# Moving the key bias from TensorE to VectorE, and the sum of the key's two parts to GpSimd

## The diff under test

The bias bk is loaded as rows on all 128 partitions, and the constants for the bias matmul are gone (two memsets, five small VectorE instructions). `project_kv` loses its seventh matmul. ScalarE copies the values and signals; VectorE adds bk to the keys on their way out of the bank into `k_sb`, which frees the bank. From SBUF, ScalarE makes relu(-k), then relu(k) in place, then exp(-relu(-k)); GpSimd adds the two parts. `sum_state` waits for GpSimd's semaphore in place of the bank's.

```diff
 # TensorE
-                        pe.matmul(M[bank][:], xt[:, ec, t * P:t * P + P], w[:, ec], start=(k == 0), stop=False)
+                        mm = pe.matmul(M[bank][:], xt[:, ec, t * P:t * P + P], w[:, ec], start=(k == 0),
+                                       stop=(k == 3 * EC - 1))
                         k += 1
-                pe.matmul(M[bank][:, 0:E], ones_r[:], bk_parts[:], start=False, stop=True).then_inc(m_filled, 1)
+                mm.then_inc(m_filled, 1)
-            def sum_state(h, kv_drained):
+            def sum_state(h):
-                pe.wait_ge(m_drained, kv_drained)
+                pe.wait_ge(k_made, h.at(NT, NT))
 # ScalarE, keys_values(h, t, mu)
                 act.activation(v_sb[:, t, :, 0:P], M[bank][:, E:2 * E].rearrange("p (c m) -> p c m", c=EC),
-                               ACT.Identity)
-                after(act, m_drained, u - 1)
-                act.activation(exp_k[:, t % 2], M[bank][:, 0:E], ACT.Relu, scale=-1.0,
-                               bias=ones[:, 0:1]).then_inc(relu_k_made, 1)
+                               ACT.Identity).then_inc(v_taken, 1)
+                act.wait_ge(m_drained, u + 1)
+                after(act, k_made, h.at(NT, t - 1))
+                act.activation(exp_k[:, t % 2], k_sb[:, t], ACT.Relu, scale=-1.0).then_inc(relu_k_made, 1)
                 act.wait_ge(relu_k_made, h.at(NT, t + 1))
+                act.activation(k_sb[:, t], k_sb[:, t], ACT.Relu)
                 act.activation(exp_k[:, t % 2], exp_k[:, t % 2], ACT.Exp, scale=-1.0).then_inc(exp_k_made, 1)
 # VectorE; called at the same places as before
-            def make_k(h, t, mu):
+            def key_rows(h, t, mu):
                 _, bank = mu.take()
-                dve.wait_ge(exp_k_made, h.at(NT, t + 1))
-                dve.tensor_tensor(k_sb[:, t], exp_k[:, t % 2], M[bank][:, 0:E], ALU.max).then_inc(m_drained, 1)
+                dve.wait_ge(v_taken, h.at(NT, t + 1))
+                dve.tensor_tensor(k_sb[:, t], M[bank][:, 0:E], bk_all[:], ALU.add).then_inc(m_drained, 1)
 # GpSimd
+            def make_k(h, t):
+                pool.wait_ge(exp_k_made, h.at(NT, t + 1))
+                pool.tensor_tensor(k_sb[:, t], exp_k[:, t % 2], k_sb[:, t], ALU.add).then_inc(k_made, 1)
                 pool.tensor_tensor(r1[:, 1], var1[:, 1], minus_half[:], ALU.pow).then_inc(r1_made, 1)
+                if h.n < NH - 2:
+                    make_k(h.ahead(2), 2)
+                    make_k(h.ahead(2), 3)
                 pool.tensor_tensor(r1[:, 0], var1[:, 0], minus_half[:], ALU.pow).then_inc(r1_made, 1)
             def half(h):
+                if h.n < NH - 2:
+                    make_k(h.ahead(2), 0)
+                    make_k(h.ahead(2), 1)
                 power1(h)
```

More of the change, by code:

```diff
@@ L134, in block_kernel @@
         ones = sb("ones", [P, P])
-        ones_r = sb("ones_r", [P, P], F32R)
         head_mask = sb("head_mask", [P, HB, HD])
@@ L160, in block_kernel @@
         b1_lo = sb("b1_lo", [P, HC])
-        bk_parts = sb("bk_parts", [P, E], F32R)
-        bk_last = sb("bk_last", [2, E])
-        row_sign = sb("row_sign", [2, 1])
+        bk_all = sb("bk_all", [P, E])
         bv_all = sb("bv_all", [P, E])
@@ L236, in block_kernel @@
         wo_raw = y2[:, 0, 0:EC, :]
-        bk_row = y2[0:2, 1, NT - 1, :]
         w1_raw = g[:, 0:4, :].rearrange("p a s -> p (a s)")
@@ L263, in block_kernel @@
         exp_k_made = sem("exp_k_made")
+        v_taken = sem("v_taken")
+        k_made = sem("k_made")
         state_summed = sem("state_summed")
@@ L355, in _ @@
             pool.memset(ones[:], 1.0).then_inc(setup_made, 1)
-            pool.memset(f32(ones_r[:]), 1.0).then_inc(setup_made, 1)
-            pool.memset(f32(bk_parts[:]), 0.0).then_inc(setup_made, 1)
             pool.memset(minus_half[:], -0.5).then_inc(setup_made, 1)
@@ L361, in _ @@
             pool.memset(head_mask[:], 1.0).then_inc(setup_made, 1)
-            pool.wait_ge(setup_made, 7)
+            pool.wait_ge(setup_made, 5)
             pool.affine_select(out=ident[:], in_=ident[:], compare_op=ALU.not_equal, fill=1.0, base=0,
@@ L367, in _ @@
                                pattern=[[-HD, HB], [0, HD]], channel_multiplier=1).then_inc(setup_made, 1)
-            pool.wait_ge(setup_made, 9)
+            pool.wait_ge(setup_made, 7)
             pool.affine_select(out=head_mask[:], in_=head_mask[:], compare_op=ALU.is_ge, fill=0.0, base=HD - 1,
@@ L379, in rows_plus_bo @@
                 rows.then_inc(x_bo_made, 1)
+            def make_k(h, t):
+                pool.wait_ge(exp_k_made, h.at(NT, t + 1))
+                pool.tensor_tensor(k_sb[:, t], exp_k[:, t % 2], k_sb[:, t], ALU.add).then_inc(k_made, 1)
+            for t in range(NT):
+                make_k(Half(0), t)
+            for t in range(NT):
+                make_k(Half(1), t)
             pool.wait_ge(rows_loaded, 48)
@@ L619, in _ @@
                 project_q(Half(0), c, fu)
-            pe.wait_ge(prep, PREP_BK)
             pe.wait_ge(w_lo_made, 2)
@@ L629, in _ @@
             project_q(Half(1), 1, fu, at_hi, at_lo)
-            sum_state(Half(0), NT)
+            sum_state(Half(0))
             for t in range(NT):
@@ L640, in _ @@
             mm.then_inc(t_filled, 1)
-            sum_state(Half(1), 2 * NT)
+            sum_state(Half(1))
             assert tu.k == T_PRO and mu.k == M_PRO and fu.k == F_PRO
@@ L696, in half @@
                         project_kv(t, mu)
-                    kv_drained = mu.first + mu.k
                 pe.wait_ge(z_made, h.at(NT, NT))
@@ L706, in half @@
                 if near:
-                    sum_state(h.ahead(2), kv_drained)
+                    sum_state(h.ahead(2))
                 pe.wait_ge(t_drained, h_turned)
@@ L847, in _ @@
             act.dma_start(vec[:], vectors).then_inc(vec_loaded, 16)
-            act.dma_start(bk_row, bk.rearrange("(a e) -> a e", a=1).to_broadcast([2, E])).then_inc(bk_loaded, 16)
+            act.dma_start(bk_all[:], bk.rearrange("(a e) -> a e", a=1).to_broadcast([P, E])).then_inc(bk_loaded, 16)
             act.wait_ge(setup_made, SETUP)
@@ L1128, in _ @@
             done(dve.tensor_copy(gc2[:, :, 1], vec[:, VEC["c2"][0]:VEC["c2"][0] + HC]))
+            assert steps[0] == PREP_VEC
             dve.wait_ge(bk_loaded, 16)
[L1130 to L1140, removed]
             dve.wait_ge(w_loaded[1], 16)
@@ L1168, in _ @@
             sum_abs(0, w1_raw, 0, HC // 2)
-            make_k(Half(0), 0, mu)
+            key_rows(Half(0), 0, mu)
             sum_abs(0, w1_raw, HC // 2, HC)
-            make_k(Half(0), 1, mu)
+            key_rows(Half(0), 1, mu)
             sum_abs(1, w2_raw, 0, HC // 2)
-            make_k(Half(0), 2, mu)
+            key_rows(Half(0), 2, mu)
             sum_abs(1, w2_raw, HC // 2, HC)
-            make_k(Half(0), 3, mu)
+            key_rows(Half(0), 3, mu)
             settled()
@@ L1191, in _ @@
             round_w(0, w1_raw)
-            make_k(Half(1), 0, mu)
+            key_rows(Half(1), 0, mu)
             clip_w(w1_raw)
-            make_k(Half(1), 1, mu)
+            key_rows(Half(1), 1, mu)
             floor_w(w1_raw, w1_t[:].rearrange("p c h -> p (c h)"))
             done(dve.tensor_copy(c1_parts[:, :, 0], vec[:, VEC["c1"][0]:VEC["c1"][0] + EC]))
-            make_k(Half(1), 2, mu)
+            key_rows(Half(1), 2, mu)
             settled()
@@ L1201, in _ @@
             assert steps[0] == PREP_TERN1
-            make_k(Half(1), 3, mu)
+            key_rows(Half(1), 3, mu)
             dve.wait_ge(w_loaded[2], 16)
@@ L1253, in half @@
                 if near:
-                    make_k(h.ahead(2), 0, mu)
+                    key_rows(h.ahead(2), 0, mu)
                 if h.n >= 2:
@@ L1261, in half @@
                 if near:
-                    make_k(h.ahead(2), 1, mu)
+                    key_rows(h.ahead(2), 1, mu)
                 if late:
@@ L1280, in half @@
                     if near:
-                        make_k(h.ahead(2), t, mu)
+                        key_rows(h.ahead(2), t, mu)
                 stats_drained = tu.first + tu.k
@@ L1382, in _ @@
                                   ALU.mult).then_inc(last_out_made[0], 1)
[L1386 to L1392, removed]
+SETUP = 9
+PREP_VEC = 4
+PREP_ABS = 9
+PREP_TERN1 = 16
+PREP_END = 18
+PREP_TERN2 = 25
 ROUND = 1.5 * 2 ** 23
```

## The program it belongs to

```python
def feature_map(x): return elu(x) + 1.0
q = feature_map(x @ Wq.T + bq)
k = feature_map(x @ Wk.T + bk)
v = x @ Wv.T + bv
KV = einsum('bhsd,bhsm->bhmd', k, v)              # per batch and head, over all 1024 rows
Z = 1.0 / (einsum('bhsd,bhd->bhs', q, k.sum(axis=2)) + 1e-06)
attn = einsum('bhsd,bhmd,bhs->bshm', q, KV, Z) @ Wo.T + bo
x = layernorm(x + attn)
h = layer_norm(gelu(layer_norm(x) @ ternary(w1).T + b1))
x = layernorm(x + h @ ternary(w2).T + b2)
```

## Where the time went without the edit

| what | value |
|---|---|
| median of three executions | 638.34 us |
| the profiled execution: its time, its span | 637.35 us, 635.6 us |
| TensorE matmul (PE) busy | 596.8 us, 94% |
| VectorE (DVE) busy | 529.3 us, 83% |
| ScalarE (ACT) busy | 384.0 us, 60% |
| GpSimd (POOL) busy | 388.7 us, 61% |
| chain of work that ended last | PE 70%, DVE 18%, POOL 5%, issue 4%, ACT 2% |
| bias matmuls (line 532) | 64, 279 ns median |
| value copy out of the M bank (line 817) | 64, 383 ns mean |
| granted TensorE clock, share of full speed | 0.986 |

### One profiled run, no edit

The page is one execution under the profiler, slowest core; times in us unless marked ns, Lnnn a source line. Parts: engine busy times, 40 slices in busy tenths (PEclk is TensorE's granted clock), DMA queues, the critical chain, the costliest instruction groups (busy, mean ns, idle before and its releaser), DMA issues.

```text
span 635.6 us, 12091 instructions
## 1 busy us (share of the span) xinstructions
PE 596.8 (94%) x3878; PEld 525.2 (83%) x3878; DVE 529.3 (83%) x1335; ACT 384.0 (60%) x657; POOL 388.7 (61%) x557
## 2 busy tenths in 40 slices
PE   4996999999999999999999999999999999998795
PEld 3784688988888898888889888888889888886685
DVE  5766787879998789888898799887898798778786
ACT  6633847567584756757574775757477575604461
POOL 1405218369393857849395774939576592974873
PEclk9997999999999999999999999999999999999798
DMA  8401000010202020110202011020200101000002
GB/s 292 163 1 34 33 34 29 7 35 9 93 1 99 0 69 30 37 62 0 99 0 97 2 50 49 0 99 0 99 0 34 35 1 68 0 34 2 15 19 101
DMA packets 8385, 29.09 MB, mean 46 GB/s; under 512 B 1058, under 2 KB 1444, under 8 KB 8100
## 3 DMA queue, kind: packets, MB, share of 16 engines
q1 hardware_dynamic: 8208, 28.71, 12.9%
q10 hardware_dynamic: 148, 0.02, 0.0%
HBM read 20.33 MB, written 8.39 MB: 45 GB/s over the span
## 4 chain that ended last, share of the span: by engine, by line
PE 70%; DVE 18%; POOL 5%; issue 4%; ACT 2%; DMA 1%; DVEq 0%; ACTq 0%; SPq 0%; POOLq 0%
PE M L609 17%; PE F L591 15%; PE T L506 10%; PE F L518 7%; PE M L530 7%; PE state L543 4%; PE T L557 4%; PE T L569 4%; DVE y L1040 3%; DVE z L1061 3%; DVE st L1044 3%; DVE q_t L968 2%; DVE st L1021 1%; DVE g_lo L1095 1%; POOL mean_rows L405 1%
## 5 line engine op out<-in xcount | busy, mean ns | idle before, releaser
L1095 DVE SCALAR_TENSOR_TENSOR g_lo<-g,vec,g_hi 128x512 fp32r<-128x512 f32 x128 | 119.7, 937 | 31.4 <-ACT g_hi L835 30.9
L830 ACT ACTIVATE g<-F,b_all,step 128x512 f32<-128x512 f32 x128 | 99.6, 778 | 76.0 <-PE F L591 73.2
L609 PE MATMUL M<-w_t,g_hi 128*128 128x256 f32 x496 | 125.9, 291 | 1.9 <-DVE g_lo L1095 1.6
L609 PE MATMUL M<-w_t,g_lo 128*128 128x256 f32 x496 | 122.9, 283 | 0.0
L591 PE MATMUL F<-at_hi,w_t 128*128 128x512 f32 x256 | 107.1, 418 | 0.0
L434 POOL TENSOR_TENSOR r<-var,minus_half 128x4 f32<-128x4 f32 x16 | 17.5, 1091 | 143.8 <-DVE var L1053 143.8
L591 PE MATMUL F<-at_lo,w_t 128*128 128x512 f32 x256 | 101.2, 395 | 0.0
L609 PEld LDWEIGHTS M<-w_t,g_hi 128*128 128x128 f32 x496 | 94.4, 190 | 3.9 <-DVE g_lo L1095 2.0
L609 PEld LDWEIGHTS M<-w_t,g_lo 128*128 128x128 f32 x496 | 94.7, 191 | 1.2
L1021 DVE BATCH_NORM_STATS2 st<-T 128x6 f32<-128x512 f32 x128 | 87.4, 686 | 4.4 <-PE T L506 4.4
L835 ACT ACTIVATE g_hi<-g,vec 128x512 fp32r<-128x512 f32 x128 | 89.7, 713 | 0.0
(11 more groups left out here) (168 smaller groups left out, 1471.2 us busy)
## 6 DMA issues: line engine op xcount, KB each, us to landing
xt_raw<-in_x_turned SPq DMA_DIRECT2D x16, 512.0 KB, 3.7
x_bo<-in_x SPq DMA_DIRECT2D x16, 512.0 KB, 3.3
out<-y SPq DMA_DIRECT2D x15, 512.0 KB, 2.9
g<-in_w SPq DMA_DIRECT2D x2, 1024.0 KB, 8.8
attn<-in_wkv SPq DMA_DIRECT2D x1, 512.0 KB, 4.6
out<-y SPq DMA_DIRECT2D x2, 256.0 KB, 2.0
y<-in_wq SPq DMA_DIRECT2D x1, 256.0 KB, 2.8
y<-in_wo SPq DMA_DIRECT2D x1, 256.0 KB, 12.0
```

What stands on the lines that cost most here:

```text
L609: mm = pe.matmul(rows[:, 0:E], part[:, h.par, j, t * P:t * P + P], w2_t[:, j], start=(j == 0 and part is g_hi), stop=(j == HC - 1 and part ...
L830: act.activation(g[:, j], F[bank][:], ACT.Gelu, scale=step[:, 0:1], bias=b1_all[:, j:j + 1]).then_inc(gelu_made, 1)
L1095: dve.scalar_tensor_tensor(g_lo[:, h.par, j], g[:, j], vcol("g2", j), f32(g_hi[:, h.par, j]), ALU.mult, ALU.subtract).then_inc(g_lo_made, 1)
```

## Measured

The edit cost 5.2% of the run time.

The kernel after takes 672.38 us (median of 6), the kernel before 639.01 us in the same series: a ratio of 1.0515, 95% interval 1.0486 to 1.0544. The change makes the kernel 33 us slower. The profiled execution took 671.74 us, its span is 669.9 us.

What follows compares the result with a forecast made beforehand. TensorE, busy 94% of the span, was taken to bound the kernel. 638.3 + 29 (chain ahead of `feed_1`) - 3 (bias matmuls) + 2 (prologue) = 666 us, range 648 to 682.

Steps and rivals of the forecast that it cites:

- the main term: Ahead of `feed_1`: a longer chain through VectorE, ScalarE and GpSimd starts it about 2.1 us later in 14 halves, 29 us.
- The prologue: Before the loop: the same serial chain of eight tiles costs some 2 us more than the dropped preparation saves.
- held up in the middle of its powers: GpSimd in each half: runs late behind the keys, but idles before the next half; no time added to the sum.
- The bias matmuls: 64 matmuls in `project_kv`: at most 7.7 us gained; TensorE recovers those of tiles 0 and 1, 0.24 us a half, 3 us.
- The strongest way to the other side: At `sum_state` and `hi_parts`: existing work fills the waits, 7.7 us gained, 631 us; chance of over 0.5% faster 0.06.

## Looking back

### Why the prediction came out right, and where its terms were off

The forecast was 666 us, slower, in a range of 648 to 682; the kernel after took 672.38 us against 639.01 before, ratio 1.0515. The direction, the place and the mechanism of the main term were right. The prologue, a side term, was mis-sized by a factor of three. The forecast was 28 us more than before, 33 were measured.

**The main cause.** A serial chain ahead of `feed_1` (the first feed-forward product) cost 28.75 of the 34 us. The keys of tiles 2 and 3 now pass through VectorE (bank to SBUF), ScalarE (relu, relu, exp), GpSimd (add), and between the tiles stands the value copy that VectorE's next tile waits for. The chain stands ahead of `sum_state` (keys times values) and, on ScalarE, ahead of `hi_parts`, both of which TensorE needs before `feed_1`. The prediction said 2.1 us later in each of 14 halves, 29 us. The two traces give 28.75 us for the stretch from the transposes of z to `feed_1`: 1.8 to 1.95 us in 13 of the halves, and 3.5 in one, where `sum_state` also ran at the lower TensorE clock. So a half was forecast a little too dear, and the nearly exact sum owes some 1.6 us to that clock, which the prediction didn't have.

That the length and the place of the chain cost, and not the added work, is shown by three runs. With the value copy of tile 3 moved ahead of tile 2's key operations, and all work kept, the kernel took 659.33 us, 13 us less. With relu(k) and GpSimd's add left out as well it took 644.06 us, and the stretch from z to `feed_1` was back at 4.78 us, from 6.60 (4.65 before). With all work kept, and the keys moved behind `hi_parts` with `sum_state` behind two blocks of `feed_1`, every second half of the loop took 36.9 us, against 38.4 in the kernel after and 36.8 before; the other halves lost time elsewhere, below. In the kernel after, a tile costs the chain 0.31 to 0.45 us from the start of each ScalarE operation to the next, and 0.49 us of idle ScalarE for the hand-over to VectorE and back.

The Trainium skill says in "Trainium Architecture — The Big Picture", section "Inside one NeuronCore", that each engine has its own instruction stream and that engines meet only through semaphores. The trace agrees: `hi_parts` on ScalarE, which needs nothing from the keys, started 0.72 us behind the transposes of z before (315.05 against 314.33) and 3.85 us behind them after (337.29 against 333.44), because the key operations stand ahead of it in ScalarE's program.

**GpSimd.** The prediction said that GpSimd, held up in the middle of its powers, would run late but lose nothing, as it idles before the next half. In the kernel after that is so: with the adds left out the kernel took 665.23 us, 7 us less, not 33. But it holds only as long as VectorE has slack. When the keys were put behind `hi_parts`, and `sum_state` and VectorE's `make_kv` (the state made ready for attention, in every second half) were moved later, `feed_1` came 3.4 us sooner and the kernel still took 674.65 us. VectorE waited 61.8 us for rows that GpSimd makes behind the keys, some 4.3 us in each half of the loop; the halves without `make_kv` took 36.9 us all the same, those with it 41.4 us. Without the adds that order took 654.13 us, its halves 36.8 and 38.0 us. So the adds cost 3.4 us in a half with `make_kv` and 0.1 us in one without. The rest of the extra time in the halves with `make_kv` was not separated. The chain of waits, which gives GpSimd 43%, is no measure of what its new work costs: 5% of it is the new adds, the rest is work that GpSimd did before.

**The bias matmuls.** The prediction put them at 7.7 us at most and 3 us in effect, because those of tiles 2 and 3 stand ahead of a wait for z. The wait is there: TensorE stood 0.42 to 0.44 us for z in a half of the loop before and 0.64 to 0.65 after, which takes up nearly all of the 0.24 us. In the whole kernel the traces give 1.8 us less from `feed_1` to the next `project_o` and 0.3 us less from there to z, 2.1 us together. With the bias matmuls alone left out, the kernel took 637.13 us against 639.06, a ratio of 0.9985 with 1 in its interval. So the gain side is some 2 us where 3 were forecast, and as a time of its own it can't be told from nothing.

**The prologue is the term that was mis-sized.** The prediction put the chain of eight tiles there at "some 2 us more" than the dropped preparation saves; the prologue measured 6.80 us more. Read from starts in the two traces: the first matmul is 1.64 us later (7.51 to 9.15); the second `sum_state` another 2.93 us (33.16 to 37.73 is 4.57 in all), the serial chain of eight tiles, at 1.93 us from tile to tile; the 16 matmuls of that `sum_state` 1.68 us more (1.78 to 3.46 us between its start and the next operation's); and 0.55 us behind it. The prediction had seen only the chain, less what the dropped preparation saves. The first part goes with the load of the bias as rows on 128 partitions in place of 2 (128 KB in place of 2): ScalarE could start on the first x tile at 4.98 us before and at 6.62 after, with the load waited for in both. In the run with the bias matmul alone removed, which kept the small load, it was 5.00 us; in five variants of the kernel after, all with the large load, 6.77 to 7.90. The Trainium skill, "DMA: Bandwidth & Descriptors", section "Queues, rings and completion order", says that each DMA engine goes round between the queues that have work; the large bias load is on ScalarE's queue, beside the loads of x on SyncE's, which fits. The load's size was not varied by itself, so this part is argued, not shown. The part at `sum_state` is the clock, as is what follows it up to 42.8 us (below).

**The strongest way to the other side**, in the prediction, was that the waits would be filled by work that is there anyway, and the bias matmuls' 7.7 us come in full: 631 us. The trace of after shows TensorE standing there instead: its program is in fixed order, and what could have filled the 1.7 us stood behind the wait.

### What to carry to other kernels

Before work is moved off a busy engine, write down the chain that its result then takes, engine by engine, with what stands ahead in each program, and compare its end with the start of what consumes it. Here 0.48 us of a busy TensorE, of which 0.12 could be seen in the period of a half, was exchanged for 1.9 us of chain. Of several tiles that pass through the same engines, do the first step of all of them before the second step of any: that order alone was worth 13 us. And when work is moved out of the way of one consumer, look at what stands behind it in its own engine's program. Here the delay came back there, and cost time only in the halves where the engine that waits for it had other work to catch up with.

### What the runs showed of the hardware

TensorE's clock fell beside two short waits. In the prologue of the kernel after it stood 1.88 us for GpSimd's last key (35.85 to 37.73). The granted clock was 0.99 from 34 to 36 us and 0.50 from 36.00 to 37.70, so it fell as the wait began, and TensorE's work from there to 42.8 us ran at the lower of its two levels (windows of the kernel after: start:end, length, busy us of TensorE, its weight loads, VectorE, ScalarE and GpSimd, granted clock as a share of full speed, DMA share, GB/s):

```profile
35.00:42.60 7.60, 5.72 (x27) 5.36 (x27) 2.35 (x9) 1.36 (x4) 6.37 (x10) 0.56 0.00 0
500.00:518.00 18.00, 18.00 (x118) 15.75 (x117) 16.99 (x33) 13.29 (x23) 17.67 (x23) 1.00 0.00 0
526.00:534.00 8.00, 6.21 (x40) 5.84 (x39) 5.11 (x20) 6.13 (x12) 4.12 (x8) 0.81 0.00 0
```

The first row has a granted clock of 0.56; the second, a stretch of the loop without waits, has 1.00. In the first, the 16 matmuls of `sum_state` took 3.46 us to the start of the next operation, in place of 1.78 before. It happened once more in the loop (third row); there the granted clock was still 1.00 in the 1.79 us of the wait, and 0.50 from 530.9 to 534.3:

```profile
530.73 3.63 PE L555 MATMUL state<-v_sb,k_sb 128*128 128x129 f32 x16 [1.79 <-POOL k_sb L380]
```

That half took 39.9 us from `feed_1` to `feed_1`, its neighbours 38.4 and 38.5. The other 12 halves with this wait stood 1.70 or 1.71 us in the same place and kept the full clock. The length of the wait alone doesn't decide it: with GpSimd's adds left out TensorE waited 1.12 us in the prologue, and its clock fell there all the same (`sum_state` again 3.46 us); with the keys moved behind `hi_parts` six halves had a wait of about 2.5 us, and the clock fell beside five of them. What sets it off was not found. The Trainium skill, "TensorE: Matmul & The Clock Gate", section "What's actually happening", gives the two levels as 1.2 and 2.4 GHz; the nearly doubled time of `sum_state` (3.46 against 1.78 us) agrees with that. The two places cost some 2.2 us (1.68 in `sum_state`, 0.55 behind it) and 1.4 us of the 34. So the clock is the smaller part of the loss.

GpSimd's add of two 128x256 operands in SBUF took 0.73 us (mean of 64), VectorE's add of the same size, with one operand in the bank, 0.42 us (mean of 64). As one operation the price is small; what counted was where it stood.
